# A ViT tower on one core: a new plan of PSUM banks, half groups as units of order, fewer and merged products

**Trace summary.** How to read it: one execution, slowest core, us unless ns; L and a number is a source line. 1 busy time by engine, 2 the same in 40 slices (tenths; PEclk the granted TensorE clock), 3 DMA queues, 4 the chain that set the end, 5 groups by cost and what they waited for, 6 DMA issues and landing times.

```text
span 299.9 us, 4369 instructions
## 1 busy us (share of the span) xinstructions
PE 235.0 (78%) x1460; PEld 223.1 (74%) x1460; DVE 206.1 (69%) x501; ACT 143.9 (48%) x298; POOL 15.4 (5%) x25
## 2 busy tenths in 40 slices
PE   1374016559358499979779899999999999999995
PEld 1274106448247499869768899999999999999994
DVE  4537799999956546999947559977782157734442
ACT  2377841994125366984231678844126532222120
POOL 4101000000101100000011100001000000000000
PEclk9999555976859689999997999999999999999998
DMA  5686204000000142000000153000025300054000
GB/s 150 232 276 250 80 0 172 21 0 0 0 0 2 42 111 62 2 1 2 0 3 0 53 175 104 0 0 4 0 58 161 127 2 0 5 105 96 21 2 23
DMA packets 12985, 17.60 MB, mean 59 GB/s; under 512 B 2321, under 2 KB 10916, under 8 KB 12836
## 3 DMA queue, kind: packets, MB, share of 16 engines
q1 hardware_dynamic: 12692, 17.22, 19.4%
q10 hardware_dynamic: 272, 0.11, 0.2%
HBM read 16.33 MB, written 0.99 MB: 58 GB/s over the span
## 4 chain that ended last, share of the span: by engine, by line
PE 56%; DVE 20%; ACT 8%; issue 6%; DMA 6%; POOL 1%; SPq 1%; DVEq 0%; ACTq 0%; POOLq 0%
PE PG L841 15%; PE PA L861 13%; PE PG L843 9%; PE PF L861 9%; DMA gates<-in_w_egu 4%; PE PQ L841 3%; DVE S L647 2%; PE PQ L843 2%; DMA gates<-in_w_cls 2%; DVE K L668 1%; PE PF L869 1%; DVE stats L570 1%; DVE stack L598 1%; PE PQ L851 1%; PE PF L841 1%
## 5 line engine op out<-in xcount | busy, mean ns | idle before, releaser
L841 PE MATMUL PG<-stack,hi_egu 128*128 128x222 f32 (+1 forms) x288 | 62.1, 324 | 4.9 <-DVE hid_s L789 3.4
L500 ACT ACTIVATE act<-PG,columns 128x222 f32<-128x222 f32 (+3 forms) x56 | 27.8, 505 | 60.5 <-PE PG L843 60.2
L789 DVE SCALAR_TENSOR_TENSOR hid<-PG,columns,act 128x222 f32<-128x222 f32 (+3 forms) x52 | 27.2, 523 | 34.0 <-PE PG L843 23.3
L841 PEld LDWEIGHTS PG<-stack,hi_egu 128*128 128x128 f32 x288 | 45.9, 193 | 6.1 <-issue 5.1
L861 PE MATMUL PA<-w_ed,hid 128*124 128x192 f32 (+1 forms) x240 | 46.2, 328 | 1.9 <-DVE hid L798 1.9
L843 PE MATMUL PG<-stack,lo_egu 128*128 128x222 f32 (+1 forms) x192 | 42.8, 305 | 0.0
L861 PEld LDWEIGHTS PA<-w_ed,hid 128*124 128x124 f32 (+1 forms) x240 | 38.6, 183 | 3.3 <-issue 3.1
L843 PEld LDWEIGHTS PG<-stack,lo_egu 128*128 128x128 f32 x192 | 31.9, 191 | 0.0
L861 PE MATMUL PF<-w_down,mix_hid 128*124 128x192 f32 (+1 forms) x120 | 24.7, 340 | 0.4 <-ACT mix_hid L477 0.2
L358 POOL TENSOR_TENSOR rstd<-var,minus_half 112x2 f32<-112x2 f32 (+3 forms) x12 | 12.3, 1025 | 228.3 <-DVE var L578 228.3
L798 DVE TENSOR_TENSOR hid<-hid,gates 128x222 f32<-128x222 f32 (+1 forms) x48 | 21.8, 465 | 1.0
(11 more groups left out here) (190 smaller groups left out, 431.4 us busy)
## 6 DMA issues: line engine op xcount, KB each, us to landing
gates<-in_w_egu SPq DMA_DIRECT2D x6, 512.0 KB, 6.6
gates<-c_rows SPq DMA_DIRECT2D x16, 138.8 KB, 2.8
gates<-c_rows SPq DMA_DIRECT2D x16, 92.5 KB, 2.7
gates<-c_rows SPq DMA_DIRECT2D x16, 83.2 KB, 2.5
w_ed<-in_w_ed SPq DMA_DIRECT2D x1, 1152.0 KB, 13.2
gates<-c_rows SPq DMA_DIRECT2D x16, 55.5 KB, 2.5
gates<-in_w_up SPq DMA_DIRECT2D x2, 384.0 KB, 4.7
pat<-in_patches SPq DMA_DIRECT2D x2, 370.0 KB, 4.0
```

Source lines behind the costliest of these rows:

```text
L500: nc.scalar.activation(act[0:prt, n % 2, 0:G.n], PG[0:prt, 2 * n % 3, 0:G.n], ACT.Silu, bias=bias).then_inc(act_silu, 1)
L789: V_.scalar_tensor_tensor(out, PG[0:prt, bank, 0:G.n], bias, act[0:prt, i, 0:G.n], ALU.add, ALU.mult).then_inc(mul_done, 1)
L841: mm(out, w_hi[:, slot, cols], x[:, p, 0:G.n], start=(p == 0), stop=False, skip_group_check=True)
```

**Old kernel.**

- time, median of 3 (lowest to highest): 302.93 us (301.81 to 303.68)
- the profiled execution: time, span: 301.7 us, 299.9 us
- busy share of the span: TensorE, VectorE, ScalarE: 78%, 69%, 48%
- mean granted clock of TensorE: 0.906 of full
- chain that ended last: TensorE, VectorE, ScalarE, issue, DMA: 56%, 20%, 8%, 6%, 6%

**Reference program.**

```python
h = concat(cls_tok, patches @ W.T)                 # (32, 37, 192), patches of 256 pixels
x = layernorm(h)
# attention: bidirectional WKV
a = ln(x, ln1_w, ln1_b)
k, v, r = a @ Wk.T, a @ Wv.T, sigmoid(a @ Wr.T)
y = bi_wkv(decay / T, first / T, k, v)             # two scans over the tokens, with a running maximum:
#   M = max(mf, mb, k + u); y = (e^(mf-M) af + e^(mb-M) ab + e^(k+u-M) v)
#                             / (e^(mf-M) bf + e^(mb-M) bb + e^(k+u-M))
x = x + (r * y) @ Wo.T
f = ln(x, ln2_w, ln2_b)
x = x + sigmoid(f @ Wr_f.T) * (square(relu(f @ Wk_f.T)) @ Wv_f.T)       # hidden 768
h = h + x
# experts: 16 of inner size 96, all computed, four weighted by the router; a shared one of inner size 192
z = layernorm(h)
s = sigmoid(z @ router_w.T + router_b)             # best 2 of 4 groups by their two best, then best 4 experts
c = 2.5 * s[top4] / sum(s[top4])
moe = sum_e c_e * ((silu(z @ gWg_e + gbg) * (z @ gWu_e + gbu)) @ gWd_e + gbd)
shared = (silu(z @ sWg + sbg) * (z @ sWu + sbu)) @ sWd + sbd
return h + moe + shared
```

**Modification.**

- PSUM: PG has two banks instead of three, one for gates (the shared expert's first unit has both halves in the other), one for values. The freed bank, PX, takes the whole front of groups 2 and 3, one half at a time, and the output products of groups 1 to 3. PF is then left to group 0's front and to the middles.
- A group's patch product, transposes and output product are done per bank, and these halves, like the steps of k/v/r and of the scans, can be placed one by one in the three lists; all three lists are new.
- k's and v's tails (channels 128 to 191) share one product; the shared expert's gate and value tails share another; the router's high and low weights stand side by side. This makes 5 products instead of 6, 3 instead of 4, and 3 matmuls per tile instead of 5.
- One decay array serves both scan directions, shifted by one column. `base` has two buffers, the third norm a buffer of its own.

```diff
-CROW = 96
+HALF = SCH * INNER - 128
+CROW = HALF
...
-    yield from ((m, 128, 2, 256, True) for m in ("k", "v", "r"))
+    yield from ((m, 128, 2, cols, True) for m, cols in (("k", 256), ("v", 128), ("r", 256)))
...
-        dec_f, dec_b = sb("dec_f", [128, WK]), sb("dec_b", [128, WK])
+        dec = sb("dec", [128, WK + 1])
...
-        x1, base, gate_r = (sb(n, [TP, TILES, C]) for n in ("x1", "base", "gate_r"))
-        h1 = [sb(f"h1_{i}", [TP, TILES, C]) for i in range(2)]
-
-        norm = [None, *(sb(f"norm{i}", [TP, TILES, C]) for i in (1, 2))]
-        norm.append(norm[2])
+        x1, gate_r = (sb(n, [TP, TILES, C]) for n in ("x1", "gate_r"))
+        base, h1 = ([sb(f"{n}_{i}", [TP, TILES, C]) for i in range(2)] for n in ("base", "h1"))
+
+        norm = [None, *(sb(f"norm{i}", [TP, TILES, C]) for i in (1, 2, 3))]
...
-        PG = pb("PG", [128, 3, 512])
+        PG = pb("PG", [128, 2, 512])
         PA = pb("PA", [128, 2, 512])
+        PX = pb("PX", [128, 512])
+
+        def shared_bank(g):
+            return g >= 2
 
         def front_banks(g):
-            return PG[:, 0:2, :] if g == 1 else PF
+            return [PX, PX] if shared_bank(g) else [(PG if g else PF)[:, k, :] for k in range(2)]
+
+        def o_banks(g):
+            return [PX, PX] if g else [PF[:, k, :] for k in range(2)]
+
+        def rows_of(bank, G, a, b):
+            return bank[0:G.tp, 0:(b - a) * C].rearrange("p (t c) -> p t c", c=C)
...
+            for bank, a, b in G.banks:
+                act_e.wait_ge(pe_tok, at(pe_tok, g, bank + 1))
+                if g >= 2 and bank == 0:
+                    act_e.wait_ge(x1_ready, at(x1_ready, g - 2, 1))
+                nc.scalar.activation(h0[g % 2][0:G.tp, a:b, :], rows_of(P[bank], G, a, b), ACT.Copy).then_inc(tok_out, 3 - G.rounds)
+                yield f"tok{bank}"
...
+            tail = G.blocks[1]
+
+            def tails(dst, low, high):
+                nc.scalar.activation(dst[0:64, tail], P[1][low, 0:G.half], ACT.Copy)
+                nc.scalar.activation(dst[64:128, tail], P[1][high, G.half:G.n], ACT.Copy).then_inc(act_kvr, 1)
+
+            lower, upper = slice(0, 64), slice(64, 128)
+            since(act_e, z_ready, g)
+            act_e.wait_ge(pe_kvr, at(pe_kvr, g, 1))
+            nc.scalar.activation(K[:, 0:G.n], P[0][:, 0:G.n], ACT.Copy).then_inc(act_kvr, 1)
+            yield "k"
+            act_e.wait_ge(pe_kvr, at(pe_kvr, g, 2))
+            tails(K, lower, lower)
+            yield "kt"
+            tails(V, upper, upper)
+            yield "vt"
+            act_e.wait_ge(act_kvr, at(act_kvr, g, 2))
+            for h, s in enumerate(G.blocks):
+                last = nc.scalar.activation(mx[:, OWN + s.start:OWN + s.stop], K[:, s], ACT.Identity, bias=first[:, h:h + 1])
+            last.then_inc(act_kf, 1)
+            yield "kf"
+            act_e.wait_ge(pe_kvr, at(pe_kvr, g, 3))
+            nc.scalar.activation(V[:, 0:G.n], P[0][:, 0:G.n], ACT.Copy).then_inc(act_kvr, 1)
+            yield "v"
+            act_e.wait_ge(pe_kvr, at(pe_kvr, g, 4))
+            tails(R, lower, upper)
+            yield "rt"
+            act_e.wait_ge(pe_kvr, at(pe_kvr, g, 5))
+            nc.scalar.activation(R[:, 0:G.n], P[0][:, 0:G.n], ACT.Copy).then_inc(act_kvr, 1)
+            yield "r"
...
+        def gate_bank(n):
+            return 0 if n else 1
+
         def act_experts(act_e, g):
             G = GROUP[g]
             for n in range(UNITS):
-                prt, bias = (INNER, sgb[0:INNER, n:n + 1]) if n < SCH else (128, egb[:, n - SCH:n - SCH + 1])
+                gate = HALF if n == 0 else 128
...
-                nc.scalar.activation(act[0:prt, n % 2, 0:G.n], PG[0:prt, 2 * n % 3, 0:G.n], ACT.Silu, bias=bias).then_inc(act_silu, 1)
+                nc.scalar.activation(act[128 - gate:128, n % 2, 0:G.n], PG[0:gate, gate_bank(n), 0:G.n], ACT.Silu, bias=bias).then_inc(act_silu, 1)
...
-            v.wait_ge(pe_o, at(pe_o, g, 1))
             v.wait_ge(act_x0, at(act_x0, g, 1))
             for bank, a, b in G.banks:
-                step(V_.tensor_tensor(x1[0:G.tp, a:b, :], x1[0:G.tp, a:b, :], rows(PF, G, bank, a, b), ALU.add))
-            settle()
+                v.wait_ge(pe_o, at(pe_o, g, bank + 1))
+                V_.tensor_tensor(x1[0:G.tp, a:b, :], x1[0:G.tp, a:b, :], rows_of(o_banks(g)[bank], G, a, b), ALU.add).then_inc(x1_out, 3 - G.rounds)
+                if bank < G.rounds - 1:
+                    yield f"x1{bank}"
+            v.wait_ge(x1_out, at(x1_out, g, 2))
             rs = (slice(0, G.tp), slice(0, G.tiles))
-            V_.tensor_tensor(base[rs], h0[g % 2][rs], x1[rs], ALU.add).then_inc(x1_ready, 1)
+            V_.tensor_tensor(base[g % 2][rs], h0[g % 2][rs], x1[rs], ALU.add).then_inc(x1_ready, 1)
...
-            for a in (dec_f, dec_b):
-                for h, s in enumerate((slice(0, N), slice(N, WK))):
-                    setup(nc.vector.tensor_scalar(a[:, s], S[:, s], decay[:, h:h + 1], None, ALU.add))
+            for h, s in enumerate((slice(0, N), slice(N, WK))):
+                setup(nc.vector.tensor_scalar(dec[:, s], S[:, s], decay[:, h:h + 1], None, ALU.add))
             v.wait_ge(setup_v, count[0])
-            setup(nc.vector.memset(dec_f[:, 0:WK:T], NEG))
-            nc.vector.memset(dec_b[:, T - 1:WK:T], NEG).then_inc(consts_done, 1)
+            nc.vector.memset(dec[:, 0:WK + 1:T], NEG).then_inc(consts_done, 1)
...
         def pe_front(pe, g):
 
+            G, P, shared = GROUP[g], front_banks(g), shared_bank(g)
             pe.wait_ge(whole_in["tok"], 16)
             pe.wait_ge(pat_in, at(pat_in, g, 16))
+            parts = [(pat[:, 0, :], whole["tok"][:, 0, :]), (pat[:, 1, :], whole["tok"][:, 1, :]), (hi["mask"][:, 0, :], hi["cls"][:, 0, :])]
+            for bank, a, b in G.banks:
+                if shared and bank:
+                    pe.wait_ge(tok_out, at(tok_out, g, bank))
+                elif g >= 3:
+                    pe.wait_ge(act_kvr, at(act_kvr, g - 1, 6))
+                pe_rows(pe, G, P[bank], a, b, parts, "mask").then_inc(pe_tok, 3 - G.rounds)
+                yield f"tok{bank}"
             pe.wait_ge(consts_in, 16 * 2)
             pe.wait_ge(tok_out, at(tok_out, g, 2))
+            for k in range(2):
+                if shared and k:
+                    pe.wait_ge(act_full[1], at(act_full[1], g, k))
+                transposed(pe, G, g, 1, k, P[k])
+                yield f"tr1{'ab'[k]}"
 
             pe.wait_ge(stack_ready[1], at(stack_ready[1], g, 2))
+            main, tails = slice(0, 128), slice(128, 256)
+            need(pe, "k")
+            if shared:
+                pe.wait_ge(x1_out, at(x1_out, g - 1, 2))
+            from_stack(G, P[0][:, 0:G.n], stack1, "k", main).then_inc(pe_kvr, 1)
+            yield "k"
+            if shared:
+                pe.wait_ge(act_kvr, at(act_kvr, g, 1))
+            from_stack(G, P[1][:, 0:G.n], stack1, "k", tails).then_inc(pe_kvr, 1)
+            yield "kt"
+            need(pe, "v")
+            pe.wait_ge(act_kvr, at(act_kvr, g, 3 if shared else 1))
+            from_stack(G, P[0][:, 0:G.n], stack1, "v", main).then_inc(pe_kvr, 1)
+            yield "v"
+            need(pe, "r")
+            pe.wait_ge(act_kvr, at(act_kvr, g, 4 if shared else 3))
+            from_stack(G, P[1][:, 0:G.n], stack1, "r", tails).then_inc(pe_kvr, 1)
+            yield "rt"
+            pe.wait_ge(act_kvr, at(act_kvr, g, 5 if shared else 4))
+            from_stack(G, P[0][:, 0:G.n], stack1, "r", main).then_inc(pe_kvr, 1)
+            yield "r"
 
             pe.wait_ge(whole_in["o"], 16)
             pe.wait_ge(z_ready, at(z_ready, g, 1))
+            for bank, a, b in G.banks:
+                if g and bank:
+                    pe.wait_ge(x1_out, at(x1_out, g, bank))
+                elif 1 <= g < LAST:
+                    pe.wait_ge(act_full[1], at(act_full[1], g + 1, 2))
+                elif bank == 0:
+                    pe.wait_ge(act_kvr, at(act_kvr, g, 6))
+                pe_rows(pe, G, o_banks(g)[bank], a, b, [(Zm, whole["o"][:, 0, :]), (Zt[G.n], whole["o"][:, 1, :])]).then_inc(pe_o, 3 - G.rounds)
+                yield f"o{bank}"
 
         def pe_mid(pe, g):
 
             G = GROUP[g]
             pe.wait_ge(x1_ready, at(x1_ready, g, 1))
-            transposes(pe, G, g, 2, PF)
+            since(pe, stack_ready[3], g)
+            for k in range(2):
+                transposed(pe, G, g, 2, k, PF[:, k, :])
             yield "tr2"
...
+            for t in range(G.tiles):
+                x = [stack3[g % 2][:, p, G.ts[t]:G.ts[t] + G.tp] for p in range(3)]
+                out = PQ[0:G.tp, t * 2 * EXPERTS:(t + 1) * 2 * EXPERTS]
+                mm(out, x[0], router[:, 0, :], start=(t == 0), stop=False, skip_group_check=True)
+                mm(out, x[1], router[:, 1, :], start=False, stop=False, skip_group_check=True)
+                last = mm(out[:, 0:EXPERTS], x[2], router[:, 0, 0:EXPERTS], start=False, stop=True, skip_group_check=True)
```

(103 more changed lines are left out.)

113 lines of the change are left out of this document (49 added, 64 removed), and 69 rows, old and new, of tables (ACT_ORDER, DVE_ORDER, PE_ORDER).

**Forecast.** It took VectorE to set the pace until about 150 us and TensorE to be full from 180 us. Its sum, 302.9 - 3.5 - 5 - 3.5 + 2, was written as 293.9 us; it predicted 293.5 us, range 284 to 303.

**Effect.** Faster: a run takes 5.9% less time than it did.

| | before | changed kernel |
|---|---|---|
| time, median | 302.84 us | 285.04 us (283.49 to 285.47) |
| ratio, 95% interval | | 0.9409 (0.9369 to 0.945) |
| profiled execution: time, span | 301.7, 299.9 us | 283.49, 281.7 us |
| TensorE busy, matmuls | 235.0 us, 1460 | 227.2 us, 1400 |
| TensorE idle in the span | 64.9 us | 54.5 us |

The kernel is 17.8 us faster. Of the 18.2 us between the spans, 7.8 are TensorE work and 10.4 are gaps.

A forecast was written before the change was run, and what follows sets the result against it.

The forecast's parts named there:

- The start: ScalarE and VectorE before group 0's exponentials: moving weight splits and half the decay set-up later saves 3.5 us.
- Fewer, merged products: TensorE's shared-expert, k/v/r and router products: about 6 us less work, of which 5 us counts.
- Packing: Fronts of groups 2 and 3 in their own bank start earlier, filling TensorE gaps from 60 to 150 us: 3.5 us.
- New waits for value products: TensorE's value products wait for the previous unit's multiplication, with one gate product between instead of two: 2 us lost.
- strongest way to a slower kernel: VectorE busy when TensorE needs the multiplication, in some 35 of 52 units at 0.5 us: 17 us, giving 309 us.

**Why the prediction was right, and which term was too small.**

The forecast was 293.5 us, from 284 to 303, faster; 285.04 us was measured. The direction held, and two of the three gains that it counted, the start and the fewer products, were borne out. That the time lies inside the range, by 1.0 us, is partly luck, since no term stood for the main cause. The written sum has a slip: 302.9 - 3.5 - 5 - 3.5 + 2 is 292.9, not 293.9. So the terms made a gain of 10.0 us, and 17.8 us were measured.

- **The start.** The forecast gave 3.5 us to taking three weight splits out of ScalarE's path ahead of group 0's exponentials, together with some low-part splits and half of the decay set-up on VectorE. The mechanism is there: the exponentials began at 25.60 us instead of 32.14, and group 0 left its front (the step `base`) at 46.66 us instead of 51.76. With only ScalarE's splits put back into the changed kernel it took 2.0 us longer by the medians, 3.4 us by the ratios to the kernel before; taken out of the kernel before alone they gave 1.6 us (ratio 0.9946, 0.9916 to 0.9976). VectorE's part was not run alone, so 3.5 us for the whole is neither shown nor refuted. The forecast named the third split's wait for its DMA; the trace of the kernel before shows only 1.0 us of such waits for the three splits (0.65 + 0.18 + 0.19 us), and 3.2 us of the splits' own work. ScalarE takes the steps in the order of its list; the Trainium skill, PSUM — Partial Sum Buffer, section "Engine vs sequencer instructions", says that the queues of ScalarE and VectorE are strictly first in, first out. The traces agree: ScalarE's third split began at 30.40 us while input for the exponentials lay ready from about 27.5 us.
- **Fewer, merged products.** Forecast 5 us; with the 60 matmuls put back the kernel took 289.15 us, so they are worth 4.1 us by the medians (5.2 us by the ratios). Right. TensorE's work fell by 7.8 us, and as TensorE is full from 180 us on, most of that shows in the time. One part was set too low: the shared expert's wide products fell by 3.6 us (11.0 to 7.4), where the forecast allowed 2.75 us at most.
- **Packing: the step that failed.** The forecast gave 3.5 us to the bank of its own and to earlier fronts of groups 2 and 3, which were to fill gaps of TensorE. It took VectorE as the limit up to 150 us and did not look at what VectorE and the gaps waited for: from 90 to 120 us VectorE was busy only 17.29 us of 30. The gaps did fill, by more than that: from 60 to 150 us TensorE was busy 75.2 us instead of 68.0, and x1 of groups 2 and 3 came some 27 us earlier (138.3 and 194.3 us, against 165.1 and 221.8). The main cause of the measured gain is that group 1 leaves its front earlier, and the later groups with it. The front's last result, x1 (the rows with the output product added), was formed at 99.1 us in the kernel before and at 82.0 us in the changed one. Of these 17.1 us, 6.4 are the hand-over from the output product's input to x1 (13.3 against 6.9 us): before, the product shared the banks PF with group 0's middle and group 2's patch product, and x1 stood behind group 0's routing on VectorE. The other 10.7 us come from the start (5.1 us) and from VectorE's order (5.6 us), where weight splits and the end of group 0's middle now stand behind group 1's last steps. With group 1's output product and x1 alone put behind group 0's routing in the changed kernel (same work, same banks) it took 297.34 us, 12.3 us longer; of the 13.5 us between the two spans 13.2 were there when group 1's middle ended. This shows that such a delay reaches the end in full. It does not show that the hand-over made 12.3 of the 17.8 us, as it lasted 17.8 us in that run, 4.5 us longer than in the kernel before, and as group 2's k, v and scans moved with it. No run put VectorE's order alone back. The three prices, each taken with the rest of the change in place, make 2.0 + 4.1 + 12.3 = 18.4 us by the medians and 3.4 + 5.2 + 13.0 = 21.6 us by the ratios, both above the whole: they are not shares of it.
- **What the banks have to do with it.** In the old program the output product waits until the next group's patch rows have been copied out of PF, and group 1's `rf`, a first product of its middle, waits until group 2's r has left PF. The kernel before with lists that let group 1 out ahead of group 0's routing took 321.88 us: x1 gained only 3.8 us, and VectorE stood 7.37 us for the product, but group 2's patch product was still in front of it for 4.2 us, and group 1's middle ended 19.6 us later. That fits the view that the order needs the bank; it is argued, not shown, since the only such list kept the patch product in front and was moved in many other places.
- **New waits for value products.** The forecast charged 2 us. TensorE's waits for the silu and the multiplication ahead of gate and value products fell from 4.8 us (3.4 + 1.0 + 0.4) to 2.4 us (1.2 + 1.2), so no added wait of this kind shows. The danger was real all the same: the forecast's strongest way to a slower kernel was VectorE being busy elsewhere when the multiplication was wanted, at 309 us. With the new banks and products under the old lists the kernel took 338.01 us, with 23.9 us of such waits, more of them for the silu (12.6 us) than for the multiplication (6.1 + 5.2 us). Of the two sets of lists run with two banks, only the one arranged for them kept these waits small.

**What to carry to other kernels.**

Where every engine follows a fixed list, follow one group's hand-overs between stages through the timelines of both kernels, and note how late each is: here the output product's input (86.1 against 75.4 us) and x1 (99.1 against 82.0 us) showed where the time came from, and no share of busy time over the whole span did. At each step ask which buffer and which other group's steps stand in front of it. A new plan of banks and the lists made for it are one change: the new banks under the old lists made this kernel 11.7% slower, and one list with part of the new order's idea in the old banks 6.7%.

**What the runs showed that was not expected.**

- **A late step in the middle is carried to the end in full.** In the changed kernel group 1's x1 came at 81.98 us and the rest took 199.7 us. With it put back behind the routing it came at 94.63 us, and the rest took 200.6 us; with the three weight splits put back ahead of the exponentials it came at 87.81 us, and the rest took 199.8 us. VectorE was idle for much of the later stretches (12.49 us busy of 30 from 210 to 240 us in the changed kernel), and still no slack absorbed the delay: from x1 on TensorE was busy 185.7 of the 199.7 us. The kernel before also took 200.8 us from its x1 on, but that is not the same work: 1226 matmuls against 1206. With the merged products' work put back into the changed kernel it took 204.8 us for 1256 matmuls.
- **TensorE's clock at the start differs between runs of the same start.** In the changed kernel's profile the granted clock was 1.00 from 15 to 25 us (2.4 GHz), and group 0's first k product's three high matmuls took 0.59 us. In the profiles of the run with the splits put back and of the one with group 1's output late, whose TensorE lists are the same there, the clock stood at 0.50 (1.2 GHz) from 15 us on and the same group took 0.98 us; from 10 to 15 us TensorE had been busy under 0.4 us in all three. In the latter run group 0's `base` was 1.75 us later, which is near the spread between repetitions of the changed kernel (283.49 to 285.47 us). The Trainium skill, TensorE: Matmul & The Clock Gate, section "What's actually happening", calls the number of slow matmuls at a kernel's start variable from run to run; these traces agree in that the same list of matmuls met either level.
- **A later order also costs clock.** With group 1's output late, TensorE did the same 1400 matmuls in 236.4 us instead of 227.2 us. Of these 9.2 us, 3.4 lie ahead of group 0's `base` (24.6 against 21.2 us for 93 matmuls) and belong to the clock at the start. From there on 1309 matmuls took 211.8 us instead of 206.0 us, at a mean granted clock of 0.92 against 0.96: of the 11.8 us that the order costs, 5.8 are slower work and 6.0 us longer gaps.
